# A gated cell between two routed feed-forward layers: passes laid end to end, and both routes of a tile in one set of instructions

**Trace summary.** How to read it: one execution, slowest core, us unless ns; L and a number is a source line. 1 busy time by engine, 2 the same in 40 slices (tenths; PEclk the granted TensorE clock), 3 DMA queues, 4 the chain that set the end, 5 groups by cost and what they waited for, 6 DMA issues and landing times.

```text
span 1737.7 us, 41039 instructions
## 1 busy us (share of the span) xinstructions
PE 1202.6 (69%) x7100; PEld 1026.3 (59%) x7100; DVE 1591.5 (92%) x14616; ACT 1532.7 (88%) x7142; POOL 57.5 (3%) x72
## 2 busy tenths in 40 slices
PE   6574748677684967758497684858768485876486
PEld 5464737575563756647375663647656374765385
DVE  4599999999999999999999999999999999998984
ACT  3599999989998999999999999999999999998982
POOL 0000000000000000000000000000000000000000
PEclk9677769889696988969799796979979697897797
DMA  5715335090622609063270805418081441807200
GB/s 120 166 38 128 79 84 123 10 198 4 143 63 62 146 7 199 4 131 77 52 157 5 189 16 113 95 32 177 5 173 32 102 106 24 184 3 162 44 2 4
DMA packets 78838, 150.38 MB, mean 87 GB/s; under 512 B 53040, under 2 KB 62192, under 8 KB 62192
## 3 DMA queue, kind: packets, MB, share of 16 engines
q1 hardware_dynamic: 78576, 147.77, 39.1%
HBM read 142.41 MB, written 5.31 MB: 85 GB/s over the span
## 4 chain that ended last, share of the span: by engine, by line
DVE 43%; PE 21%; ACT 14%; issue 13%; DMA 5%; POOL 2%; SPq 2%; POOLq 0%; DVEq 0%; ACTq 0%
DVE PR L728 10%; DVE UU L740 8%; DVE WT L734 7%; DVE HG L673 6%; PE cell_ps L372 5%; DVE DEL L728 4%; ACT HS L472 4%; DVE PQ L748 4%; PE acc_ps L346 4%; ACT QS L531 3%; PE up L331 3%; PE up L332 3%; ACT qs_ps L531 3%; ACT SR L538 2%; DMA QB<-query_rows 2%
## 5 line engine op out<-in xcount | busy, mean ns | idle before, releaser
L728 DVE CUSTOM_DVE_ANT_0 PR<-SR,KB 128x33 f32<-128x33 f32 x4096 | 618.5, 189 | 49.7 <-ACT SR L538 37.5
L538 ACT ACTIVATE SR<-UU 128x64 f32<-128x64 f32 x2048 | 516.1, 252 | 87.6 <-DVE UU L740 59.7
L531 ACT ACTIVATE qs_ps<-SR,BT 128x32 f32<-128x32 f32 x2016 | 568.1, 282 | 11.3
L531 ACT ACTIVATE QS<-SR,BT 128x32 f32<-128x32 f32 x2016 | 523.9, 308 | 0.0
L346 PE MATMUL acc_ps<-WD,HG 128*128 128x128 f32 x2048 | 363.1, 293 | 151.9 <-DVE HG L673 148.5
L734 DVE TENSOR_TENSOR WT<-KB,DEL 128x64 f32<-128x64 f32 x2048 | 445.9, 218 | 11.9 <-issue 0.2
L346 PEld LDWEIGHTS acc_ps<-WD,HG 128*128 128x128 f32 x2048 | 285.6, 194 | 232.6 <-DVE HG L673 228.3
L748 DVE TENSOR_TENSOR PQ<-SR,QB 128x128 f32<-128x128 f32 x1024 | 383.6, 375 | 12.1 <-DMA QB<-query_rows 11.7
L728 DVE DVE_READ_ACCUMULATOR2_ANT DEL<- 128x1 f32 x4096 | 340.1, 83 | 0.8 <-issue 0.2
L372 PE MATMUL cell_ps<-PQ,IDENT 128*128 128x128 f32 (+1 forms) x2048 | 280.9, 278 | 0.0
L372 PEld LDWEIGHTS cell_ps<-PQ,IDENT 128*128 128x128 f32 x2048 | 267.8, 193 | 15.9 <-issue 5.3
(11 more groups left out here) (114 smaller groups left out, 1263.7 us busy)
## 6 DMA issues: line engine op xcount, KB each, us to landing
KB<-key_rows SPq DMA_DIRECT2D x256, 264.0 KB, 14.2
QB<-query_rows SPq DMA_DIRECT2D x256, 256.0 KB, 17.1
key_rows<-KT SPq DMA_DIRECT2D x64, 33.0 KB, 2.2
WU<-in_w_up SPq DMA_DIRECT2D x4, 512.0 KB, 6.7
WD<-in_w_down SPq DMA_DIRECT2D x4, 512.0 KB, 7.3
query_rows<-QT SPq DMA_DIRECT2D x64, 32.0 KB, 2.0
XA<-in_x SPq DMA_DIRECT2D x32, 32.0 KB, 2.1
out_y<-OT SPq DMA_DIRECT2D x32, 32.0 KB, 1.9
```

The costliest lines, as they stand in the source:

```text
L531: ins = act.activation(QS[h][:, hh, :], SR[:, (t - 1) % RING, g, 0:N], ACT.Identity, scale=beta[:, hh, h, t:t + 1])
L538: act.activation(SR[:, t % RING, g_of(h), 0:N], UU[:, g_of(h), :], ACT.Tanh).then_inc(s_done, 1)
L728: ins = dve.tensor_tensor_reduce(PR[:, g, :], SR[:, (t - 1) % RING, g, :], KB[:, t, g, :], 1.0, 0.0, ALU.mult, ALU.add, DEL[:, g:g + 1])
```

**Timings so far.**

- median of three runs: 1739.16 us
- profiled execution: its own time / its span: 1739.72 us / 1737.7 us
- VectorE (DVE) busy: 1591.5 us (92%), 14616 instructions
- ScalarE (ACT) busy: 1532.7 us (88%), 7142 instructions
- TensorE (PE) busy: 1202.6 us (69%), 7100 instructions
- GpSimd (POOL) busy: 57.5 us (3%)
- granted TensorE clock, mean: 0.84
- chain of waits: DVE, PE, ACT, issue, DMA: 43%, 21%, 14%, 13%, 5%

**Computes.**

```python
x = L0_attn_x                                     # [2, 1024, 128], float32
x = x + 0.5 * ffn(layernorm(x), ...)              # first feed-forward
x = x + cell(layernorm(x), ...)                   # recurrent cell, 8 heads of 32 x 32 state
x = x + 0.5 * ffn(layernorm(x), ...)              # second feed-forward, same weights

def ffn(x):                                       # 64 experts of width 64, the best 8 per row, and a shared one
    shared = silu(x @ Ws_up) @ Ws_down
    aff = x @ centroids.T
    _, idx = top_k(aff + expert_biases, 8)
    w = sigmoid(take_along_axis(aff, idx)); w = w / (sum(w) + 1e-8)
    cw = zeros(T, 64).at[rows, idx].add(w)
    h = silu(einsum('td,edf->etf', x, W_up))
    return shared + einsum('etd,te->td', einsum('etf,efd->etd', h, W_down), cw)

def step(S, (k, v, q, beta)):                     # cell: 1024 steps in order, k, v, q, beta from silu(x @ W_in.T)
    kn = k / (norm(k) + 1e-6)
    S = tanh(beta * S + (v - S @ kn) * kn)
    Sq = S @ q
    return S, Sq * silu(Sq)                       # then @ W_out.T
```

**Change tried.** Passes are laid end to end: pass p has its gate products (VectorE) in every second step, from step 44 of iteration p - 1 to step 42 of iteration p, the Silu (ScalarE) two steps ahead of each product, and the two first up products (TensorE) before that; two PSUM buffers serve the chunks instead of four, since the other two belong to the cell's projections. The first pass and those at the end have places of their own. Both routes of an iteration (u = 0 and 1) become one set in the odd steps of slots 22 to 78: where an instruction can take both, it is one instruction of double width. The carried copies X1P, X2P and BT give way to double buffers, the affine step of beta moves from VectorE to ScalarE, keys are stored before queries and each is waited for by itself, the cell's output product comes in two halves, and the placing of v in two separate steps. The shared expert has a place of its own in the pass.

```diff
+BUFS = 4
+FIRST_GATE, GATE_EVERY = 44, 2
+BEFORE_TURN = (STEPS - FIRST_GATE) // GATE_EVERY
+SHARED_UP, SHARED_SILU, SHARED_DOWN = 10, 14, 18
+LAST_TILE_PASS = TILES + 2
+def gate_at(p, e):
+    if p == 0 or p == LAST_TILE_PASS:
+        return p * STEPS + 2 + e
+    if p == 1:
+        return STEPS + 2 + e * 41 // EC
+    if p == TILES and e >= BEFORE_TURN:
+        return TILES * STEPS + e - BEFORE_TURN
+    if p == TILES + 1:
+        return TILES * STEPS + 31 + e
+    return (p - 1) * STEPS + FIRST_GATE + GATE_EVERY * e
+def silu_at(p, e):
+    slow = p != 1 and p != TILES + 1 and not (p == TILES and e >= BEFORE_TURN)
+    return gate_at(p, e) - (2 if slow else 1)
+def first_up_at(p, e):
+    if p in (0, 1, LAST_TILE_PASS):
+        return p * STEPS
+    if p == TILES + 1:
+        return gate_at(p, 0) - 2
+    return gate_at(p, 0) - 4 + 2 * e
+def deep(p):
+    return 4 if p in (0, LAST_TILE_PASS) else 2
...
+STATS, AGGR, EPS = (22, 38), (23, 39), 40
+XN, BIASED, MAX, REPLACE, CHOSEN, PICKED = (43, 46), 54, (55, 58), (59, 62), 63, 66
+TOTAL, SCALED, INVERSE, WEIGHTS = 67, 70, 71, (74, 75)
+ROUTE_DVE = (STATS, AGGR, EPS, XN, BIASED, MAX, REPLACE, CHOSEN, PICKED, TOTAL, SCALED, INVERSE, WEIGHTS)
+ROUTE_PE, ROUTE_ACT = (46, 47, 75), (47, 50, 78)
+FIRST_ROUTE_DVE = ((108, 0), (109, 0), 110, (112, 0), 117, (118, 0), (119, 0), 120, 121, 122, 123, 124, (125, 0))
...
-GD, GT, GA = 13, 3, 3
-PD, PP, PT, PA = 9, 2, 3, 7
+    if k == 0:
+        return FIRST_ROUTE_DVE, FIRST_ROUTE_PE, FIRST_ROUTE_ACT
+    if k == TILES:
+        return LAST_ROUTE_DVE, LAST_ROUTE_PE, LAST_ROUTE_ACT
+    return ROUTE_DVE, ROUTE_PE, ROUTE_ACT
...
+SECOND_HALF_SUMS, FIRST_HALF_SUMS = (2, 6, 10, 14, 18, 22), (66, 70, 74, 78, 82, 86)
+LAST_SUMS = (98, 100, 102, 104, 106, 108, 110, 112)
+CELL_SILU, CELL_PRODUCT, CELL_MATMUL, CELL_SUM = (90, 26), (98, 30), 31, 34
+X1_AT, OUT_AT = 86, 87
+INPUTS_DVE = (88, 89, 90, 94, 102, 105, 106, 107)
+INPUTS_PE = (94, 95, 97)
+INPUTS_ACT = (95, 97, 101, 103, 110, 114, 118, 122)
...
         up_ps = [ps("up0"), ps("up1"), kq_ps, vb_ps]
-        gate_ps = [ps("gate_ps"), up_ps[0]]
+        gate_ps = ps("gate_ps")
...
-                            (pa, k * PA + 4, query_rows, N, QT[:].rearrange("p (h w) -> p h w", w=N), q_stored),
-                            (pd, k * PD + 8, key_rows, W1, KT[:], k_stored)):
+                            (pd, k * PD + 8, key_rows, W1, KT[:], k_stored),
+                            (pa, k * PA + 4, query_rows, N, QT[:].rearrange("p (h w) -> p h w", w=N), q_stored)):
                         sp.wait_ge(done, count)
                         for b in range(B):
                             dst = rows_dram.rearrange("s t (b h) w -> b t h s w", b=B)[b]
                             for h in range(2):
                                 sp.dma_start(dst[:, h], src[b * STEPS:(b + 1) * STEPS, 4 * h:4 * h + 4, :]).then_inc(stored, 16)
-                    sp.wait_ge(k_stored, 64 * (k + 1))
-                    sp.wait_ge(q_stored, 64 * (k + 1))
                     for r in range(NGRP):
                         if there(k - 1):
                             sp.wait_ge(pq_done, (k - 1) * STEPS + GRP * (r + 1))
-                        for rows_dram, dst, arrived in ((key_rows, KB, kb_in[r]), (query_rows, QB, qb_in[r])):
+                        for rows_dram, dst, arrived, stored in ((key_rows, KB, kb_in[r], k_stored),
+                                                                (query_rows, QB, qb_in[r], q_stored)):
+                            if r == 0:
+                                sp.wait_ge(stored, 64 * (k + 1))
...
+            def route(p):
+                both = us_of(p)[1]
+                pool.wait_ge(gd, p * GD + 1)
+                pool.tensor_tensor(RSTD[:, both], VE[:, both], POW[:, both], ALU.pow).then_inc(gp, 1)
...
+            def route(p, n):
+                us = ffns(p)
                 if n == 1:
+                    pe.wait_ge(gd, p * GD + 2)
+                    for u in us:
+                        ins = pe.transpose(gate_ps[:, P * u:P * u + P], xn[u][:], IDENT[:])
                 elif n == 2:
...
+            def up(p, e):
+                us, both, cols = us_of(p)
+                if e == 0:
+                    pe.wait_ge(ga, (p + 1) * GA)
+                    if p == LAST_TILE_PASS:
+                        pe.wait_ge(pd, TILES * PD)
+                        pe.wait_ge(pa, TILES * PA)
+                if deep(p) == 2:
+                    pe.wait_ge(gated, p * EC + e - 1)
+                elif e >= deep(p) or p > 0:
+                    pe.wait_ge(gated, p * EC + max(0, e - deep(p) + 1))
+                if p == 0 and e % (EC // QUARTERS) == 0:
+                    pe.wait_ge(experts_in[e * QUARTERS // EC], 32)
+                to = up_ps[e % deep(p)]
+                pe.matmul(to[:, cols], WU[:, e, :, :], XT[p % 2][:, both, :], start=True, stop=True)
+                pe.matmul(to[:, 256 + cols.start:256 + cols.stop], SEL[:, 2 * e:2 * e + 2, :],
+                          CT[p % 2][:, both, :], start=True, stop=True).then_inc(up_done, 1)
...
+            def down(p, e):
+                pe.wait_ge(gated, p * EC + e + 1)
+                if e == 0:
                     pe.matmul(acc_ps[:, 0:2 * D], IDENT[:], ZERO[:], start=True, stop=False)
+                us = ffns(p)
                 for u in us:
...
+            def background(k, slot):
+                for p in (k, k + 1):
+                    if ffns(p):
+                        for e in range(EC):
+                            if 2 * gate_at(p, e) == 2 * STEPS * k + slot:
+                                down(p, e)
+                                if e + deep(p) < EC:
+                                    up(p, e + deep(p))
+                        for e in range(deep(p)):
+                            if 2 * first_up_at(p, e) == 2 * STEPS * k + slot:
+                                up(p, e)
+                        if (k, slot) == (shared_at(p)[0], shared_at(p)[1][0]):
...
+            def silu(p, e):
+                us, both, cols = us_of(p)
+                act.wait_ge(up_done, p * EC + e + 1)
+                act.activation(HS[:, e % BUFS, both, :], up_ps[e % deep(p)][:, cols], ACT.Silu).then_inc(silu_done, 1)
...
+                elif n == 8:
+                    act.wait_ge(pa, k * PA + 7)
+                    act.activation(BN[k % 2][:], BN[k % 2][:], ACT.Identity, bias=MID[:], scale=0.5).then_inc(pa, 1)
...
-            def place_beta(j):
-                act.wait_ge(pd, (j + 1) * PD)
-                act.wait_ge(bs_done, 2 * STEPS * j + 2)
-                act.copy(BT[:, :, :, 1:STEPS], BN[:, :, :, 1:STEPS]).then_inc(beta_placed, 1)
...
+            def place_v(j, r, b):
                 act.wait_ge(pa, j * PA + 5)
                 act.wait_ge(kb_in[r], 64 * (j + 1))
...
+            def route_merged(p, n):
+                us, both, _ = us_of(p)
                 if n == 1:
+                    for u in us:
+                        dve.wait_ge(stats_done[u], 2 * tile_of(p, u) + 2)
+                    dve.tensor_scalar(VE[:, both], MV[:, both, 1], LN_EPS, None, ALU.add).then_inc(gd, 1)
                 elif n == 3:
...
                 elif n == 6:
+                    dve.wait_ge(gd, p * GD + 5)
+                    dve.tensor_tensor(CHOS[:, both, :], REST[:, both, :], BIAS[:, both, :], ALU.not_equal).then_inc(gd, 1)
                 elif n == 7:
+                    dve.wait_ge(gd, p * GD + 6)
+                    dve.scalar_tensor_tensor(W2[:, both, :], TH[:, both, :], 1.0, CHOS[:, both, :], ALU.add, ALU.mult).then_inc(gd, 1)
                 elif n == 8:
+                    dve.wait_ge(gd, p * GD + 7)
+                    dve.tensor_reduce(WSUM[:, 0, both], W2[:, both, :], AX.X, ALU.add).then_inc(gd, 1)
                 elif n == 9:
...
+            def gate(p, e):
+                us, both, cols = us_of(p)
+                dve.wait_ge(silu_done, p * EC + e + 1)
+                dve.tensor_tensor(HG[:, e % BUFS, both, :], HS[:, e % BUFS, both, :],
+                                  up_ps[e % deep(p)][:, 256 + cols.start:256 + cols.stop].rearrange("p (u t) -> p u t", t=P),
+                                  ALU.mult).then_inc(gated, 1)
...
-                        dve.tensor_copy(X1P[:], X1N[:]).then_inc(x1_done, 1)
...
-                        dve.tensor_copy(X2P[:], X2[:]).then_inc(x2_moved, 1)
...
-                    dve.tensor_scalar(BN[:], BN[:], 0.5, 0.5, ALU.mult, ALU.add).then_inc(pd, 1)
...
+            def cell_product(j, half):
+                steps = slice(HALF * half, HALF * half + HALF)
+                dve.wait_ge(osilu_done, 2 * j + half + 1)
+                dve.tensor_tensor(CO[:, :, :, steps].rearrange("p h b t -> p t b h"),
+                                  SQS[:, steps, :].rearrange("p t (b h) -> p t b h", b=B),
+                                  cell_ps[:, P * half:P * half + P].rearrange("p (t b h) -> p t b h", b=B, h=2),
```

(163 more changed lines are left out.)

431 lines of the change are left out of this document (145 added, 286 removed).

**Outcome.** The kernel now needs 3.8% less time.

The changed kernel took 1673.23 us (median of four runs, 1671.85 to 1674.37) against 1739.61 us before: a ratio of 0.9617, 95% interval 0.9600 to 0.9634, so 66.4 us less. The profiled execution has a span of 1670.0 us (1737.7 before).

What follows compares the result with a forecast made beforehand. VectorE was taken to bound the kernel, tied to ScalarE by the recurrent cell. Savings of 1.2 (work), 0.4 (GpSimd) and 1 us (transfers) make about 2.6 us per tile, 36 us over 14 tiles: 1704 us, 1685 to 1732 in 8 of 10.

Steps and rivals of the forecast that it cites:

- Direction: Whole kernel: faster by over 0.2% with chance 0.80, within 0.2% 0.06, slower 0.14.
- should cost nothing new: Gates in every second step, aligned with the Silu, and routes in the steps between: no new cost, no size given.
- The unchanged ends: Ends of the kernel: taken as unchanged, so the 36 us over 14 tiles were to be a little less there.
- The work of VectorE: Copies, affine step and merged route instructions in each tile: 1.6 us saved by means, counted as 1.2 us for overlap.
- The idle time at the turn: Around each tile's turn: 0.4 us saved from the wait for GpSimd and 1 us from the transfers.
- The wait for GpSimd: GpSimd's power, waited for 4.8 us in ten tiles: one slot more saves 0.4 us per tile.
- The other term: Tile's turn, during transfers: keys stored two steps earlier and loaded first save 1 us of 2 idle us.
- The rival: TensorE stays at its lower clock, Silus wait for up products, about 4 us per tile, near 1765 us; slower 0.14.

Runs made afterwards that it cites:

- late routes: The changed kernel with passes of tiles 2 to 15 packed again, their routes moved to slots 101 to 126 and the cell's output two slots later: 1706.9 us.
- early routes: The changed kernel with passes of tiles 2 to 15 packed again into the first 42 steps after the turn, routes staying as changed: 1706.8 us.

**Why the prediction was right and wrong.**

**Main cause.** The change makes TensorE's work even. Before, a pass was packed into 47 of a tile's 64 steps and TensorE paused for the rest. In that pause (0.90 of 10 us busy) its granted clock was 0.50, and the next pass began there; inside the pass TensorE was then busy for 10 of 10 us at a clock of 1.00, and what other work needed of it came late. ScalarE stood in front of a Silu that waited for TensorE, and the recurrent cell, whose tanh is behind that Silu in ScalarE's order, kept VectorE waiting: 23.1 us of VectorE's idle time in the twelve middle cells were waits for that tanh, about 19 of them at places where ScalarE had itself waited for TensorE, and hardly any were left after. With the passes of the middle tiles packed again and all else as changed, the kernel took 1706.8 us instead of 1673.2, and VectorE's idle time in the twelve cells was 53.2 us, against 53.9 before the change and 21.2 after. With only the last two passes packed into the last cell as before, it took 1682.7 us. So packing costs 43.1 us in the changed kernel. That this is the same share of the 66.4 us is not shown: with the passes packed again the waits for the tanh were as large (24.9 us), but behind other instructions of ScalarE, whose places had been chosen for spread passes.

**Direction.** Faster was forecast, and faster it was; but 36 us were forecast and 66 measured.

**The step that failed: that spreading the gate products over every second step "should cost nothing new".** It entered the sum as zero, as a rearrangement that neither costs nor saves; the prediction gives no reason. VectorE waited in the cell's own instruction for ScalarE, and ScalarE in its list of waits for TensorE, 7.1 us at the expert Silus and 3.5 us at the cell's Silu in 950 us; after the change there is no such wait. At one tile's start 0.64 us in front of the Silu and a 0.40 us copy, with TensorE at its lower clock, became 1.06 us at VectorE. The zero missed both in the middle tiles, where 3.6 us per tile were saved and not 2.6, and in the last two cells.

**"The unchanged ends".** The time ahead of the first cell and behind the last is indeed the same within 1.1 us. But the last cell fell from 110.6 to 92.7 us, 11.7 us of it idle time of VectorE: two whole passes stood in it before, and one and two thirds stand in it now. The cell ahead of it lost 6.6 us. Together that is 24.5 us, where 2.6 us per tile would have made 5.2 at most: more than half of what the forecast missed stands in these two cells.

**The work of VectorE, forecast as 1.2 us per tile.** The size was wrong, and one item had the wrong sign. With the route instructions split again and the two copies put back, the kernel took 1686.0 us: 12.8 us, 0.8 us per tile, for those nine. The affine step of beta was counted as 283 ns saved; on ScalarE it takes 492 ns, and with it back on VectorE as well the kernel took 1675.8 us. So with the nine in place that move cost 10.3 us, and the net of all that left VectorE is 2.5 us, not 17. ScalarE had only 5.6% of the middle cells free after the change (1118.3 of 1185.0 us busy), so time taken there is not free either. The Trainium skill, "ScalarE: Activation LUTs", section "What ACT_TABLE_LOAD costs", gives about 280 ns + 0.833 ns per element for an activation whose bias is a pointer; an estimate by that page for 256 elements is 493 ns, and the trace agrees (492 ns).

**The idle time at the turn.** The wait for GpSimd was sized rightly: 4.8 us in ten tiles, none after. The other term, 1 us per tile for keys stored earlier and loaded first, was about right in size and not in cause. VectorE's idle time in the first two steps of the twelve tiles fell from 19.9 to 5.8 us, 1.2 us per tile; 7.1 us of that had been waits for the load of the queries, which went. But with queries stored first again, both stores awaited, the copy of beta and the paired placing of v put back, the kernel took 1673.5 us, 0.3 us more, and had no such waits: it was not the order of the stores. That this term came out near its number was luck.

**The rival.** A TensorE that stays at its lower clock was feared. The opposite came: 1.00 through the middle cells, 0.85 before.

**What stays open.** Undone one part at a time, the packed middle passes (33.6), the packed last passes (9.5), VectorE's instructions with the affine step (2.5) and the input path (0.3) make 45.9 us of 66.4. The other 20 us belong to combinations, or to details that no run undid: the slots that ended the wait for GpSimd (0.48 us per tile, some 8 us if it is all on the chain), the cell's inputs, whose VectorE steps come 4 to 7 slots earlier than before, ahead of the load that VectorE waited for, the halved cell product, and late routes together with the copy of beta beside a TensorE at its lower clock. With packed passes and late routes the time was 1706.9 us; at the tile's first two steps the late routes added 1.5 us in twelve tiles, and a wait that left one Silu came back at another. Nor did any run separate TensorE's clock from its backlog as a whole: both came and went with the packing. One wait at least was backlog: with the passes packed again, ScalarE's longest (1.62 us) fell where the clock was 1.00 and TensorE busy for 10 of 10 us.

**What to carry to other kernels.**

When two engines alternate in a recurrence, idle time of the busiest one may be made by a third: follow the releasers back two steps, VectorE to ScalarE to TensorE, before you call a rearrangement free. An engine that is busy 71% can still be late if its work comes in bursts, and spreading that work at a constant pace is worth more here (33.6 us against packed middle passes) than removing nine small instructions per tile (12.8 us). When a run that undoes a part brings back the same total, look whether it brings back the same waits. Moving an instruction to another engine of the pair is a trade: take its duration there from a row, not from the engine it leaves.

**What was not expected of the hardware.**

TensorE did the same work at the same busy share, 71% (872.65 of 1228.40 us before, 838.70 of 1185.00 us after), and was granted 0.85 of full speed before (between 1.00, the level of 2.4 GHz, in the pass and 0.50, that of 1.2 GHz, at the turn) and 1.00 after. The Trainium skill, "TensorE: Matmul & The Clock Gate", section "What's actually happening", puts it as "the default state is throttled, and activity releases the throttle"; the traces agree: before, 0.50 where TensorE was busy for 0.90 of 10 us and 1.00 where it was busy for all 10. The two runs with packed passes were granted 0.87 and 0.84 in the middle cells.

Packing the passes in three ways (before, with early routes, with late routes) gave 53.9, 53.2 and 55.8 us of VectorE idle time in the twelve cells, though ScalarE waited at another instruction each time. The equality is of the totals alone: before, 12.9 us of it were waits for a load and for GpSimd, with packed passes 3.4 us and none.
